# A decoder layer on eight cores: the FFN in four runs of tokens, maxima by pairwise folds, a bf16 weight pass and a new order

**Profiler page.** The page is one execution under the profiler, slowest core; times in us unless marked ns, Lnnn a source line. Parts: engine busy times, 40 slices in busy tenths (PEclk is TensorE's granted clock), DMA queues, the critical chain, the costliest instruction groups (busy, mean ns, idle before and its releaser), DMA issues.

```text
span 102.2 us, 2416 instructions; the slowest of 8 cores (99.1 to 102.2 us)
## 1 busy us (share of the span) xinstructions
PE 84.4 (83%) x922; PEld 70.3 (69%) x922; DVE 77.9 (76%) x194; ACT 52.2 (51%) x99; POOL 30.8 (30%) x59
## 2 busy tenths in 40 slices
PE   0029699999999979999999998962999999953980
PEld 0019568887898958877878596941998997932650
DVE  3322550670989999998975899998999899999961
ACT  5051047387437555738769996693660554350100
POOL 6624048049797994204600020004000200000000
PEclk9999999999999999999999999999599999999679
DMA  1897999700000000000000000000000000000023
GB/s 51 141 279 203 328 311 327 220 0 0 0 6 0 6 0 0 6 0 0 6 0 3 0 6 0 0 0 6 0 0 0 0 0 10 0 0 0 0 96 109
DMA packets 4651, 5.41 MB, mean 53 GB/s; under 512 B 544, under 2 KB 4128, under 8 KB 4640
## 3 DMA queue, kind: packets, MB, share of 16 engines
q1 hardware_dynamic: 4640, 5.26, 18.3%
HBM read 4.73 MB, written 0.52 MB: 51 GB/s over the span
## 4 chain that ended last, share of the span: by engine, by line
PE 56%; DVE 22%; ACT 9%; DMA 5%; issue 4%; DVEq 1%; SPq 0%
PE psum L1021 26%; PE psum L1066 8%; PE psum L1127 6%; PE psum L1083 6%; DMA wqk_raw<-w_qk 5%; PE psum L1192 4%; ACT act_out L446 4%; DVE am L782 4%; DVE act_out L810 3%; PE psum L1026 2%; DVE qT L645 2%; ACT A L404 2%; PE psum L1092 2%; DVE act_out L669 1%; DVE hs L755 1%
## 5 line engine op out<-in xcount | busy, mean ns | idle before, releaser
L404 ACT ACTIVATE A<-psum 128x1024 f32<-128x1024 f32 x20 | 19.8, 1023 | 10.7 <-PE psum L1066 10.7
L269 POOL TENSOR_TENSOR rs<-ve,neg_half 128x1 f32<-128x1 f32 x12 | 8.0, 664 | 36.5 <-DVE ve L578 36.4
L1066 PE MATMUL psum<-qT,kT 32*128 32x256 f32 x160 | 12.4, 427 | 0.8 <-DVE qT L645 0.8
L282 POOL TENSOR_SCALAR_AFFINE_SELECT A<-A 128x1024 f32<-128x1024 f32 x8 | 9.2, 1158 | 10.2 <-ACT A L404 10.1
L1026 PE MATMUL psum<-ident,xn 128*128 128x128 f32 x24 | 5.3, 313 | 8.0 <-DVE xn L584 8.0
L1021 PE MATMUL psum<-xn1T,wqk 128*128 128x128 f32 x64 | 10.2, 317 | 1.3 <-ACT xn1T L385 1.3
L1021 PEld LDWEIGHTS psum<-xn1T,wqk 128*128 128x128 f32 x64 | 9.3, 226 | 2.3 <-ACT xn1T L385 1.7
L1021 PE MATMUL psum<-hs,diags 128*128 128x128 f32 (+1 forms) x84 | 10.3, 277 | 0.2 <-issue 0.2
L1021 PEld LDWEIGHTS psum<-hs,diags 128*128 128x128 f32 x84 | 9.8, 192 | 0.8 <-issue 0.8
L1026 PEld LDWEIGHTS psum<-ident,xn 128*128 128x128 f32 x24 | 3.2, 159 | 10.0 <-issue 6.6
L1021 PE MATMUL psum<-xn2T,ctxT 128*128 128x128 f32 x64 | 9.6, 308 | 0.5 <-ACT xn2T L421 0.5
(11 more groups left out here) (90 smaller groups left out, 151.6 us busy)
## 6 DMA issues: line engine op xcount, KB each, us to landing
act_out<-w_up SPq DMA_DIRECT2D x1, 1024.0 KB, 8.7
act_out<-w_down SPq DMA_DIRECT2D x1, 1024.0 KB, 12.9
x_in<-x SPq DMA_DIRECT2D x4, 128.0 KB, 5.0
wqk_raw<-w_qk SPq DMA_DIRECT2D x2, 256.0 KB, 5.0
ctxT<-ctx_cols SPq DMA_DIRECT2D x1, 512.0 KB, 10.7
ctxR<-ctx_rows SPq DMA_DIRECT2D x1, 512.0 KB, 11.1
out<-xn SPq DMA_DIRECT2D x4, 128.0 KB, 1.9
wv<-w_v SPq DMA_DIRECT2D x1, 256.0 KB, 6.6
```

Of the source, the lines that this page charges most:

```text
L269: pool.tensor_tensor(rs[n][:, t:t + 1], ve[n][:, t:t + 1], neg_half[:, t:t + 1], ALU.pow).then_inc(rstd_ready[n], 1)
L282: pool.affine_select(out=own, in_=own, compare_op=ALU.is_ge, fill=0.0, base=0, pattern=[[0, SIDE], [1, P]], channel_multiplier=-1).then_in ...
L404: act.activation(A[:, group(t, side) % RING, j, :], psum[:, 2 * buf:2 * buf + 2, :].rearrange("p a n -> p (a n)"), ACT.Square, scale=QSCAL ...
L1066: ins = pe.matmul(psum[:, bank + r, m * 2 * P:(m + 1) * 2 * P], kT[row:row + ROWS, j, m, :], qT[row:row + ROWS, t, m, :, :].rearrange("p e ...
```

**Starting point.**

- time, median of 3: 103.55 us (103.36 to 103.93)
- profiled execution, its own time: 103.96 us
- its span: 102.2 us (cores 99.1 to 102.2)
- PE busy: 84.4 us, 922 matmuls
- VectorE (DVE) busy: 77.9 us, 194 instructions
- ScalarE (ACT) busy: 52.2 us, 99 instructions
- GpSimd (POOL) busy: 30.8 us, 59 instructions
- mean granted TensorE clock, this core: 0.965

**Task.**

```python
x = x + attention(layernorm(x)) @ Wo          # A = (q k)^2, causal; o = A v / (A.sum + eps)
x = x + (gelu(n @ ctx.T) * (n @ ctx.T)) @ ctx # n = layernorm(x)
h = bit_linear(layernorm(x), w1)              # 256 -> 1024
h = silu(depthwise_conv1d(h, conv_w) + conv_b)# 3 taps over tokens
x = x + bit_linear(h, w2)                     # 1024 -> 256
# bit_linear: weights round(w / mean|w|) clipped to -1..1,
# each token round(x * 127 / max|x|); both undone after the product
```

**Modification.** It touches five things. The FFN runs become four, of 127, 128, 128 and 129 tokens. The maximum of the magnitudes over 8 blocks, one reduction on VectorE per run (two in the last), becomes `Abs` on ScalarE, written over the consumed hidden values, and pairwise maxima on VectorE; only the last pair of blocks of the last run keeps a reduction. The weights' three passes (scale and min; max and add; subtract, which writes bf16) become scale and add; subtract and min, which writes bf16; and a max from bf16 to bf16. TensorE gets products that nobody reads, `keep_warm`: 9 at the start and 6 ahead of the first scores. The order of the calls is new on every engine, with V, K and the third norm transpose further ahead, and GpSimd's diagonals made tap by tap between its other calls.

```diff
-    WINDOW = ((0, HALF - 1), (HALF - 1, HALF + P - 1), (HALF + P - 1, L))
+    WINDOW = ((0, 127), (127, 255), (255, 383), (383, 512))
-    LAST_TILE = (1, 2, 3)
-    MAX_TILES = ((0, 1), (1, 2), (2, 3))
-    DOWN_WINDOW = (0, 1, 2, 2)
+    LAST_TILE = (0, 1, 2, 3)
+    MAX_TILES = ((0,), (0, 1), (1, 2), (2, 3))
+    DOWN_WINDOW = (1, 2, 3, 3)
-    PE_PAIRS = ((), (0, 1, 2, 3), (0, 2, 3))
-    MAX_PARTS = (1, 1, 2)
-    ROW_PARTS = (1, 1, 2)
+    PE_PAIRS = ((), (0, 2), (0, 1, 2, 3), (0, 2, 3))
...
+            def magnitudes(w, i):                       # ScalarE
+                a, b = WINDOW[w]
+                act.wait_ge(silu_ready, PAIRS * w + i + 1)
+                act.activation(parts(w, 2 * i, 2), act_out[:, 2 * i:2 * i + 2, a:b], ACT.Abs).then_inc(abs_ready[w], 1)
...
-            def quantise_weights(w, step):              # VectorE, steps 0, 1, 2
-                    dve.tensor_scalar(raw, raw, wscale[:, w:w + 1], 1.0, ALU.mult, ALU.min)
-                    dve.tensor_scalar(raw, raw, -1.0, MAGIC, ALU.max, ALU.add)
-                    dve.tensor_scalar(quantised(w), raw, -MAGIC, None, ALU.add)
+            def round_weights(w):
+                dve.tensor_scalar(raw_weights(w), raw_weights(w), wscale[:, w:w + 1], MAGIC, ALU.mult, ALU.add)
             def clip_weights(w, step):                  # was there, not called before
                 if step == 1:
                     dve.tensor_scalar(quantised(w), raw_weights(w), -MAGIC, 1.0, ALU.add, ALU.min)
                 else:
                     dve.tensor_scalar(quantised(w), quantised(w), -1.0, None, ALU.max)
...
-            def hidden_max(w, u):
-                dve.tensor_reduce(am[:, u, a:b], act_out[:, n * u:n * (u + 1), a:b].rearrange("p f t -> p t f"),
-                                  AX.X, ALU.max, apply_absolute_value=True).then_inc(max_ready, 1)
+            def fold_pair(w, i):
+                dve.tensor_tensor(parts(w, 0, 2), parts(w, 0, 2), parts(w, 2 * i, 2), ALU.max)
+            def fold_to_one(w):
+                dve.tensor_tensor(parts(w, 0, 1), parts(w, 0, 1), parts(w, 1, 1), ALU.max)
+            def max_of_last_pair(w):
+                dve.tensor_reduce(hs[:, NF - 2, a:b], act_out[:, NF - 2:NF, a:b].rearrange("p f t -> p t f"), AX.X,
+                                  ALU.max, apply_absolute_value=True)
+            def fold_last(w, folds, other):
+                dve.tensor_tensor(am[:, a:b], hs[:, 0, a:b], hs[:, other, a:b], ALU.max).then_inc(max_ready, 1)
...
+            def keep_warm(products, bank, after=None, operand=identb):   # TensorE
+                free(after)
+                for _ in range(products):
+                    pe.matmul(psum[:, bank, 0:P], operand[:, :], operand[:, :], start=True, stop=True)
...
             pe.wait_ge(consts_ready, 2)
+            keep_warm(9, 0, None, ones)
             pe.wait_ge(identb_ready, 1)
             pe.wait_ge(consts_ready, 9)
             norm1_transpose(0, 4, None)
             project(1, 0, 5, None)
             project(0, 0, 6, None)
+            keep_warm(6, 0, None)
             scores(0, 0, 0, None)
             norm1_transpose(1, 7, None)
             values_of(0, 4, (xn1T_ready[0], 1))
             norm1_transpose(2, 5, (k_ready[0], 1))
             project(1, 1, 6, (q_ready[0], 1))
-            project(0, 1, 7, (xn1T_ready[1], 1))
+            values_of(1, 7, (xn1T_ready[1], 1))
+            norm1_transpose(3, 5, (xn1T_ready[2], 1))
             sum_values(0, 0, 4, (v_ready[0], 1))
             sum_values(0, 1, 4, None)
+            project(0, 1, 6, (k_ready[1], 1))
```

More of the change, by code:

```diff
@@ L224, in by_head, with parts @@
             return tile[:, k, s * D:(s + 1) * D].rearrange("p (m h d) -> p m h d", m=KD, d=HD)
+        def parts(w, first, count):
+            a, b = WINDOW[w]
+            return hs[:, first:first + count, a:b]
         def diag(f, tap):
@@ L283, in mask, with tap_diagonal @@
                                    pattern=[[0, SIDE], [1, P]], channel_multiplier=-1).then_inc(masked, 1)
[L285 to L292, removed]
+            def tap_diagonal(f, tap):
+                if f == DIAG_BLOCKS[0] and tap == 0:
+                    pool.wait_ge(conv_loaded, 32)
+                    pool.wait_ge(consts_ready, 3)
+                pool.tensor_tensor(diag(f, tap), ident[:, :], cw[:, f, tap:tap + 1].to_broadcast([P, P]),
+                                   ALU.mult).then_inc(diag_ready, 1)
             def norm(n, t):
@@ L321, in _ @@
             mask(1, 1)
-            tap_diagonals(0)
-            tap_diagonals(1)
+            tap_diagonal(0, 0)
+            tap_diagonal(0, 1)
+            tap_diagonal(0, 2)
+            tap_diagonal(1, 0)
+            tap_diagonal(1, 1)
+            tap_diagonal(1, 2)
+            tap_diagonal(2, 0)
+            tap_diagonal(2, 1)
+            tap_diagonal(2, 2)
+            tap_diagonal(3, 0)
+            tap_diagonal(3, 1)
             rstd(1, 0)
[L325 to L328, removed]
+            tap_diagonal(3, 2)
+            tap_diagonal(4, 0)
             mask(2, 0)
-            tap_diagonals(6)
-            tap_diagonals(7)
+            tap_diagonal(4, 1)
+            mask(2, 1)
+            tap_diagonal(4, 2)
+            tap_diagonal(5, 0)
+            tap_diagonal(5, 1)
+            tap_diagonal(5, 2)
+            tap_diagonal(6, 0)
+            tap_diagonal(6, 1)
+            tap_diagonal(6, 2)
+            tap_diagonal(7, 0)
+            tap_diagonal(7, 1)
+            tap_diagonal(7, 2)
+            mask(3, 0)
+            rstd(2, 0)
+            mask(3, 1)
             rstd(1, 1)
[L333 to L336, removed]
+            rstd(1, 2)
             rstd(2, 1)
-            rstd(1, 2)
             rstd(1, 3)
@@ L531, in _ @@
             centre_tap(0, 7)
[L532 to L536, removed]
+            gelu(1, 1, 5)
             silu(0, 0)
+            oT_copy(3, 4)
             silu(0, 1)
             silu(0, 2)
+            magnitudes(0, 0)
+            magnitudes(0, 1)
+            magnitudes(0, 2)
             silu(0, 3)
[L541 to L558, removed]
+            magnitudes(0, 3)
+            onT_copy(3, 2)
+            xn2T_copy(2, 1)
+            gelu(2, 0, 6)
+            gelu(2, 1, 5)
+            xn2T_copy(3, 7)
+            xqT_copy(1, 2)
+            s2B_copy(0, 1)
+            gelu(3, 0, 3)
+            gelu(3, 1, 6)
+            centre_tap(1, 2)
+            centre_tap(1, 3)
+            centre_tap(1, 6)
+            centre_tap(1, 7)
+            xqT_copy(2, 7)
+            silu_of_product(1, 0, 2)
+            silu(1, 1)
+            magnitudes(1, 0)
+            silu_of_product(1, 2, 3)
+            magnitudes(1, 1)
+            magnitudes(1, 2)
+            silu(1, 3)
+            magnitudes(1, 3)
+            silu_of_product(2, 0, 4)
+            magnitudes(2, 0)
+            silu_of_product(2, 1, 5)
+            xqT_copy(3, 7)
+            magnitudes(2, 1)
+            silu_of_product(2, 2, 2)
+            magnitudes(2, 2)
+            s2B_copy(1, 3)
+            centre_tap(3, 2)
+            centre_tap(3, 3)
+            silu_of_product(2, 3, 5)
+            magnitudes(2, 3)
+            silu_of_product(3, 0, 6)
+            silu(3, 1)
+            magnitudes(3, 0)
+            magnitudes(3, 1)
+            silu_of_product(3, 2, 0)
+            magnitudes(3, 2)
+            silu_of_product(3, 3, 2)
+            s2B_copy(2, 1)
+            s2B_copy(3, 5)
         @block.vector
@@ L662, in weight_mean @@
                 dve.reciprocal(wscale[:, w:w + 1], wmean[:, w:w + 1]).then_inc(wscale_ready, 1)
-            def quantise_weights(w, step):
[L666 to L676, removed]
+            def round_weights(w):
+                dve.wait_ge(wscale_ready, w + 1)
+                dve.tensor_scalar(raw_weights(w), raw_weights(w), wscale[:, w:w + 1], MAGIC, ALU.mult,
+                                  ALU.add).then_inc(weights_quantised[w], 1)
             def clip_weights(w, step):
@@ L839, in _ @@
             split_heads(0, 6)
+            stats(0, 3)
+            moments(0, 2)
+            moments(0, 3)
+            variance(0, 2)
+            variance(0, 3)
             norm(0, 1)
[L841 to L844, removed]
             norm(0, 2)
-            variance(0, 3)
             norm(0, 3)
-            split_heads(1, 7)
             sum_weights(0)
-            denominator(0, 5)
+            split_heads(1, 6)
+            denominator(0, 7)
+            weight_mean(0, 5)
             invert_denominator(0)
-            divide(0, 5)
-            add_attention(0, 5)
+            round_weights(0)
+            divide(0, 7)
+            clip_weights(0, 1)
+            split_heads(2, 4)
+            split_heads(3, 7)
+            sum_weights(1)
+            add_attention(0, 6)
             stats(1, 0)
@@ L856, in _ @@
             variance(1, 0)
[L857 to L860, removed]
             norm(1, 0)
+            weight_mean(1, 7)
+            denominator(1, 4)
```

(215 more changed lines are left out.)

241 lines of the change are left out of this document (83 added, 158 removed).

**Outcome.** New time over old: 0.9496, so faster.

The changed kernel takes 99.08 us (median of four, 97.92 to 99.86) where the kernel before took 103.45 us in the same session: a ratio of 0.9496, 95% interval 0.941 to 0.9582. Medians are over all executions, while the ratios leave out those in a slower state that the chip falls into at times with any kernel; in the first session 97.92 and 98.68 us were left of the four. The profiled execution took 97.92 us, its span on the slowest core is 96.2 us, and the cores lie between 95.0 and 96.2 us.

A forecast was written before the change was run, and what follows sets the result against it. TensorE (84.4 us busy) and VectorE (77.9 us) carry the 102.2 us span, VectorE hardly idle from about 70 us, the head's chain through TensorE alone; 103.55 - 2.3 - 1.0 + 0.3 = 100.5 us, range 97.8 to 103.4 us.

The forecast's parts named there:

- The head: At the kernel's start, unread products fill idle TensorE before the slow first projections and scores; counted as 2.3 us saved.
- the two cases: TensorE's later pace from the projections on: 2.0 and 1.0 us, up to 1 more; only by the scores: 1 to 2.
- the second case: At the start, the early products bring TensorE's later pace only by the first scores; about 1 to 2 us go.
- VectorE's work hardly changes: Over VectorE's whole work, savings on maxima and weights against dearer taps, scaling, rounding and scalars; net near 0.5 us more.
- the maxima: On VectorE, four maxima of 7.6 us become some sixteen pairwise folds and one short reduction, about 6.5 us.
- The taps: On VectorE, eight more taps in the second run at 0.35 us, less the shorter first run's saving: 1.3 us more.
- Scaling and rounding: On VectorE, narrower scaling and rounding and a fourth set of scalars add about 1.8 us.
- The weights' passes: On VectorE, the third pass on bf16 makes both weights together 1.5 us less.
- The third weight pass: On VectorE, this pass of 1.4 us should fall by half or more on bf16; 1.5 us less for both weights.
- The smaller first run and the new order: The first run starts earlier and spreads the work, values and keys move forward; about 1 us saved.
- The other side: TensorE's pace not brought forward, longer chain stalls saturated VectorE in the last 30 us; ends at 105 us; slower 0.12.

The follow-up runs named there:

- the second session: The changed kernel timed again on one other chip against the kernel before: 99.73 us against 104.16 us, ratio 0.9559 (0.9519 to 0.9599).

**Why the prediction was right, and where one of its terms was not.**

The forecast was 100.5 us; 99.08 us was measured, 4.4 us less than before where 3 us less had been forecast. Two parts make up the gain. Taking the unread early products out of the changed kernel cost 2.5 us (ratio 0.9802 instead of 0.9559), and putting reductions back for the pairwise maxima cost 2.6 us (102.29 us instead of 99.73). These two are the main cause of the gain. The new order with its four runs of tokens alone gave 0.5 us, the weights' bf16 pass nothing. These numbers come to 5.6 us where the second session measured 4.4 us: the parts aren't independent. With products out, maxima and weights together are worth only about 1.5 us (0.9952 against 0.9802); with reductions in, the products and the weights together are worth only about 1.3 us (0.9952 against 0.9824). So on top of the new order each of the two gives some 1.4 us by itself and some 2.5 us once the other is in, and 0.5, 1.3 and 2.6 us add up to the 4.4 us. These are differences of ratios from different sessions, good to about half a microsecond each, and why each of the two gives more beside the other wasn't taken apart.

**The head: products in front of the projections and scores save 2.3 us.** Right in size (2.5 us measured, give or take 0.7), but not by the parts it was added up from. On the slowest core the projections went from 3.80 to 3.56 us, the first scores from 2.09 to 1.15, the transposes behind them from 0.62 to 0.37 and the values from 1.71 to 0.87, together 2.27 us. The forecast had 2.0 us on the projections and 1.0 us on the scores if the pace came early, up to 1 us more behind them, and 1 to 2 us in all if it came only by the scores; the 2.3 us lay between the two cases. What happened on the slowest core is the second case, with 0.24 us on the projections, and it gave more than forecast because the transposes and values behind the scores gave 1.1 us. On the other seven cores of this profile the pace came early. That the two cases met in 2.3 us is in part luck. A page of the Trainium skill, "TensorE: Matmul & The Clock Gate", section "What's actually happening", has the slow clock as the default and activity as what releases it, and says that the moment varies with where the work falls. The durations of this case agree: without the products the first scores took 2.09 us on half of the cores and 1.15 us on the other half. The granted clock does not show it, since from 7 to 16 us it says 1.00 on the slowest core of the kernel before, of the changed kernel's first profile and of the first one without the products; only the durations tell the two paces apart there. In one execution of the kernel before, the four cores whose first scores took 2.09 us had spans of 101.0 to 102.2 us, and the four where they took 1.15 us had 99.1 to 99.6 us, so a difference of the head's size is still there at the end. The same products in the kernel before gave no measurable gain (104.99 us beside 104.43, inconclusive): on half of its cores the first scores still took 1.76 us or more, at a granted clock of 0.50 on the slowest, after TensorE had waited 1.9 us for weights. So their worth is shown for the new order only.

**VectorE's work hardly changes, near 0.5 us more.** This is the step that failed. VectorE was busy for 6.1 us less, 71.8 instead of 77.9 us. The short instructions were priced by the mean duration of their group, 0.42 us for a fold and 0.35 us for a tap, where the next one starts after 0.33 and 0.26 us if it need not wait. By durations the maxima came out as forecast, 7.6 and then 6.5 us; by the time to the next start they went from 7.3 to 5.0 us. The taps, forecast at 1.3 us more, took some 0.5 us more by durations and 0.3 us less by starts. Scaling and rounding went up by 0.7 us by starts, and with the scalars by 1.6 us by durations, where 1.8 us had been forecast. The weights' passes fell by some 2.3 us, where 1.5 us had been forecast. The work outside these groups, which had no term in the sum, lasted 49.1 us in both kernels by durations; its busy time fell because its ends overlap more. In all, the durations fell by 1.2 us and the overlap grew by 4.9 us.

Most of that fall is not the gain: with the products, the folds and the new weight passes all taken out, VectorE was still busy for 3.4 us less than before, and the kernel gained 0.5 us. What counted is what the folds save where VectorE is full. The maxima of the last three runs of tokens lie between 74 and 87 us, and VectorE is busy for 9.77, 9.69 and 9.85 us of the three tens from 60 to 90 us. Of the 2.4 us that folds save, 1.7 lie there; the 0.6 us of the first run, at 58 us, changed nothing later on. The kernel with reductions lost more than these 1.7 us: on the one core compared, its last matmuls started 2.4 us later, of which 0.7 us is not accounted for, and then took 1.1 us longer at a granted clock of 0.50. No term of the forecast had either.

**The third weight pass falls by half on bf16.** Right as work: the two third passes took 1.41 and 1.23 us on fp32 and take 0.68 us each on bf16, for 2048 elements a row. "VectorE: DVE Perf Modes" of the Trainium skill, section "The perf-mode tier table", gives 1227 and 693 ns for such an operation on fp32 and bf16, and the trace agrees but for the one of 1.41 us. Counting it in one sum with the maxima was wrong: with the old passes the kernel took 99.80 us instead of 99.73, since in the twenty microseconds from 20 to 40 us, where all but the first of the six passes stand, VectorE is busy for 13.3 only.

**The smaller first run and the new order give about 1 us.** By themselves they gave 0.5 us, ratio 0.9952 (0.9913 to 0.9991). They also do away with TensorE's idle 2.4 us at 68 us and with the half clock after it. That explains little: with the idle stretches of the kernel before filled, and the clock full to the end, it took 103.97 us beside 104.43 (ratio 0.9954, 0.991 to 0.9997).

**The other side, a stalled VectorE and 105 us**, did not come: ScalarE has 6 us of magnitudes more, and VectorE waits for them for 0.4 us in all on the slowest core.

**What to carry to other kernels.**

Price a short instruction on a full engine by the distance from its start to the next start, not by its duration; with dozens of them the two ways differ by microseconds. For the same reason a fall in busy time can be mere overlap: 3.4 us less of it gave 0.5 us here. A microsecond saved on an engine counts only in the stretch where that engine is full: folds at the end of the kernel gave 2.6 us of time, and the 2.3 us less of weight passes in the middle gave nothing. Ask also what the other engines do meanwhile: where TensorE has to wait at the end, its clock can fall just before its last work. Unread products ahead of the first matmuls are worth trying where the chain runs through a slow head, but they must be measured in the very kernel, since a wait behind them can give the clock back.

**What was not expected of the hardware.**

The maxima over blocks read their elements 512 apart. Such a reduction took 3.65 us for 2040 elements a row, 1.8 ns each, and 1.92 us for 1024, where the sum of the weights, a reduction over 2048 elements that lie side by side, took 2.28 us, 1.1 ns each. "VectorE: DVE Perf Modes" of the Trainium skill, section "The perf-mode tier table", has `tensor_reduce` and fp32 `tensor_tensor` in one and the same slowest tier. The contiguous sum agrees with that, the strided maxima do not; the measurement decides. So folds with more inputs in all (three of 256 outputs and one of 128, 1792 inputs) hold VectorE for 1.2 us where one reduction of 1024 holds it for 1.84 us; at 1.1 ns an element the reduction would be no dearer than the folds, by an estimate of 1.1 us. What in the strided access costs the time wasn't tried.

The half clock of TensorE after an idle stretch of 2.4 us, in a stretch that had looked like a loss of 1.5 us or more, cost the whole kernel about half a microsecond, while VectorE was at work on a long reduction. At the very end, with reductions in the changed kernel, the same clock of 0.50 made the last sixteen matmuls 3.19 us long instead of 2.13, with nothing to hide behind.
